# Four groups of edges in flight, a spread order of small TensorE work, and layer 0's bias on VectorE, in a graph network of four layers

### What is the reference?

```python
# x: 1024 x 512 float32; src, dst: 32768 edges, sorted by dst
x = layernorm(x + L0(x))   # L0: adj = 0/1 matrix of the links, made symmetric, plus identity; deg = row sums
                           #     D^-1/2 adj D^-1/2 @ (x @ weight) + bias
x = layernorm(x + L1(x))   # L1: three GCN convolutions W1, W2, W3 in a row; edges counted with multiplicity
x = layernorm(x + L2(x))   # L2: attention over the linked nodes; q, k, v from x; masked softmax
x = layernorm(x + L3(x))   # L3: two GCN convolutions with a relu between
```

### Which lines change?

Four things are done at once. The one-hots have four slots instead of two; they lie in the room of `adj`, which is written only after the counting. The groups' sums go to four PSUM banks instead of two, so that TensorE waits for the addition of the group four before, not two before, and VectorE makes one-hots three groups ahead. The list of units has a new order: transposes stand in twos and fours between full products, and the pieces of the one-column products `tb` and `bw` alternate with those of `u` and `g1`. `SHARE` is 1300 columns instead of 1450; what is left over is done among the transposes of the links, in the banks 0 to 3. GpSimd's eight additions of `bias0` are taken out and VectorE does them after the last `ya_lo`. Besides this, the copies to `adj` come ahead of most `ya_hi`, `w1` and `w2` change places and times of loading, and step 0 of layer 0 has no transposes within it.

```diff
-SHARE = 1450
+SHARE = 1300
+SLOTS = 4
+AHEAD = SLOTS - 1
...
-        UNITS = each("xT", 0) + xw_units(0, 3) + each("xT", 1) + xw_units(3, NB - 2)
-        UNITS += each("wqT") + each("wkT") + [("bT", 0, 0)] + xw_units(NB - 2, NB - 1)
-        UNITS += each("m") + [("tb", 0, 0), ("u", 0, 0)] + each("w1T") + xw_units(NB - 1, NB)
+        x_t, q_t, k_t, w1_t = each("xT", 0) + each("xT", 1), each("wqT"), each("wkT"), each("w1T")
+        UNITS = x_t[:4] + xw_units(0, 1) + x_t[4:6] + xw_units(1, 2) + x_t[6:] + xw_units(2, 3)
+        UNITS += q_t[:2] + xw_units(3, 4) + q_t[2:] + xw_units(4, 5) + k_t + xw_units(5, 6) + [("bT", 0, 0)]
+        UNITS += each("m")[:2] + [("tb", 0, 0), ("u", 0, 0)] + each("m")[2:]
+        UNITS += w1_t[:2] + xw_units(6, 7) + w1_t[2:] + xw_units(7, 8)
         UNITS += each("w12") + [("bw", 0, 0), ("g1", 0, 0)] + each("wf") + [("g2", 0, 0)]
...
+        ORDER = []
+        for n, (kind, _, _) in enumerate(UNITS):
+            if kind in ("tb", "bw"):
+                ORDER += [(m, k) for k in range(4) for m in (n, n + 1)]
+            elif UNITS[n - 1][0] not in ("tb", "bw"):
+                ORDER += [(n, k) for k in range(4)]
...
+        UA = max(n for n, _ in ORDER[:ALONG])
+        BEHIND = [m for m in range(ALONG, len(ORDER) - 4) if ORDER[m][0] <= UA]
+        REST = [m for m in range(ALONG, len(ORDER) - 4) if ORDER[m][0] > UA]
...
-            pool.wait_ge(rows_in, 16 * 4)
-            pool.wait_ge(unit_done, upto["xT"])
-            for j in range(NB):
-                nc.gpsimd.tensor_tensor(xs[:, j, :], xs[:, j, :], bias0[:], ALU.add).then_inc(biased, 1)
...
+                if m == REST[0]:
+                    pe.wait_ge(counted, 1)
...
-                pe.wait_ge(win_added, g + 1)
+                pe.wait_ge(win_added, max(2, g + 3 - SLOTS))
...
-                    mm = chunk((g % 2) * CPG + c, g % 2, c)
+                    mm = chunk((g % SLOTS) * CPG + c, g % SLOTS, c)
...
-            for m in range(ALONG, 4 * (NU - 1)):
+            for m in BEHIND + REST[:4]:
+                piece(m)
+            for h in range(NB):
+                turn_links(h)
+                for m in REST[4 + 2 * h:6 + 2 * h]:
+                    piece(m)
+            for m in REST[4 + 2 * NB:]:
                 piece(m)
...
+            for k in range(NB):
+                copy_adj(k)
+                if k % 2 == 0 and UA + 1 + k // 2 < NU - 1:
+                    copy_unit(UA + 1 + k // 2)
+                if 2 <= k < 2 + HALF:
+                    high0(k - 2)
...
-                one_hots(0, 0)
+                for n in range(AHEAD):
+                    one_hots(n, n)
...
+                        one_hots(q * BODY + (n + AHEAD), (n + AHEAD) % SLOTS)
+                        add_window(places[n], r * G + q * BODY + n, n % SLOTS)
...
+            dve.wait_ge(rows_in, 16 * 4)
+            dve.wait_ge(unit_done, upto["xT"])
+            for j in range(NB):
+                V.tensor_tensor(xs[:, j, :], xs[:, j, :], bias0[:], ALU.add).then_inc(biased, 1)
```

More of the change, by code:

```diff
@@ L50, in gnn_kernel @@
     SCALE = float(D) ** -0.5
-    assert D == 512 and NB == 2 * HALF and G % BODY == 0 and KEYS <= 512 and G <= P
+    assert D == 512 and NB == 2 * HALF and G % BODY == 0 and BODY % SLOTS == 0 and KEYS <= 512 and G <= P
     with ExitStack() as ctx:
@@ L75, in gnn_kernel @@
         W = D * FB * 4
-        adj = sb("adj", [P, NB, N], F32R)
+        at_adj = region(NB * N * 4)
+        adj = at("adj", at_adj, [P, NB, N], F32R)
+        hot_lo = at("hot_lo", at_adj, [P, SLOTS * CPG, P], BF16)
+        hot_key = at("hot_key", at_adj + SLOTS * CPG * P * 2, [P, SLOTS * CPG, KEYS], BF16)
         count = sb("count", [P, NB, N + WIN], U16)
@@ L98, in gnn_kernel @@
         wkt = at("wkt", r2 + 2 * W, [P, FB, D], F32)
-        w2_sb = at("w2_sb", r2 + 3 * W, [P, FB, D], F32)
-        w1_sb = at("w1_sb", r2, [P, FB, D], F32)
+        w1_sb = at("w1_sb", r2 + 3 * W, [P, FB, D], F32)
+        w2_sb = at("w2_sb", r2, [P, FB, D], F32)
         w3_sb = at("w3_sb", r2 + W, [P, FB, D], F32)
         w1t = at("w1t", r2 + 2 * W, [P, FB, D], F32)
-        w12t = at("w12t", r2, [P, FB, D], F32)
+        w12t = at("w12t", r2 + 3 * W, [P, FB, D], F32)
         ya = (at("ya_hi", r2, [P, NB, D], F32R), at("ya_lo", r2 + 2 * W, [P, NB, D], F32R))
@@ L128, in gnn_kernel @@
         r4 = region(W)
-        hot_lo = at("hot_lo", r4, [P, 2 * CPG, P], BF16)
-        hot_key = at("hot_key", r4 + 2 * CPG * P * 2, [P, 2 * CPG, KEYS], BF16)
         wv_sb = at("wv_sb", r4, [P, FB, D], F32)
@@ L243, in gnn_kernel, with ended @@
         upto = {kind: n + 1 for n, (kind, _, _) in enumerate(UNITS)}
-        def unit_bank(n):
-            return bank[:, HALF + (n % 4 if n < NU - 1 else 3), :]
+        ORDER = []
[4 more added lines that the diff above has]
+                ORDER += [(n, k) for k in range(4)]
         def weight_of(m):
-            kind = UNITS[m // 4][0]
+            kind = UNITS[ORDER[m][0]][0]
             return {"T": P, "b": D // 2, "w": D // 2 if kind == "bw" else FB * P * 2}.get(kind[-1], FB * P * 2)
+        def ended(m):
+            return sum(k == 3 for _, k in ORDER[:m])
         pieces = {}
         n, credit = 0, EARLY
-        for g in range(-1, G):
+        for g in range(-1, G - 1):
             m = n
-            while credit > 0 and m < 4 * (NU - 1):
+            while credit > 0 and m < len(ORDER) - 4:
                 credit -= weight_of(m)
@@ L266, in gnn_kernel, with unit_bank @@
         ALONG = n
-        UA = n // 4
+        UA = max(n for n, _ in ORDER[:ALONG])
+        BEHIND = [m for m in range(ALONG, len(ORDER) - 4) if ORDER[m][0] <= UA]
+        REST = [m for m in range(ALONG, len(ORDER) - 4) if ORDER[m][0] > UA]
+        assert len(BEHIND) + len(REST) == len(ORDER) - 4 - ALONG and len(REST) >= 4
+        def unit_bank(n):
+            if n == NU - 1:
+                return bank[:, HALF + 3, :]
+            return bank[:, n % 4 + (HALF if n <= UA else 0), :]
         EAGER = NB - 4
@@ L304, in _ @@
                 sp.dma_start(t[:], b.partition_broadcast(P)).then_inc(rows_in, 16)
+            sp.dma_start(w1_sb[:], wview(w1)).then_inc(w_in["1"], 16)
+            sp.wait_ge(unit_done, upto["wqT"])
             sp.dma_start(w2_sb[:], wview(w2)).then_inc(w_in["2"], 16)
             sp.wait_ge(unit_done, upto["wkT"])
-            sp.dma_start(w1_sb[:], wview(w1)).then_inc(w_in["1"], 16)
             sp.dma_start(w3_sb[:], wview(w3)).then_inc(w_in["3"], 16)
-            sp.wait_ge(counted, 1)
             sp.dma_start(wv_sb[:], wview(wv)).then_inc(w_in["v"], 16)
@@ L359, in _ @@
                                         ALU.add).then_inc(sym_set, 1)
+            for h in range(NB):
+                own = slice(h * P, (h + 1) * P)
                 pool.wait_ge(adj_copied, h + 1)
@@ L402, in piece @@
             def piece(m):
-                n, k = m // 4, m % 4
+                n, k = ORDER[m]
                 kind, f, h = UNITS[n]
@@ L492, in _ @@
                         pe.wait_ge(act_hot_set, g + 1)
-                    mm = chunk((g % 2) * CPG + c, g % 2, c)
+                    mm = chunk((g % SLOTS) * CPG + c, g % SLOTS, c)
                 mm.then_inc(win_summed, 1)
-                for m in range(*pieces[g]):
+                for m in range(*pieces.get(g, (0, 0))):
                     piece(m)
@@ L503, in _ @@
                         for n in range(BODY):
-                            pe.wait_ge(win_added, r * G + q * BODY + (n + 1))
+                            pe.wait_ge(win_added, r * G + q * BODY + (n + 3 - SLOTS))
                             for c in range(CPG):
@@ L508, in _ @@
                                     pe.wait_ge(act_hot_set, r * G + q * BODY + (n + 1))
-                                mm = chunk((n % 2) * CPG + c, n % 2, c)
+                                mm = chunk((n % SLOTS) * CPG + c, n % SLOTS, c)
                             mm.then_inc(win_summed, 1)
@@ L515, in turn_links @@
                 if h == 0:
-                    pe.wait_ge(unit_out, NU - 1)
+                    pe.wait_ge(unit_out, UA + 1)
                 if h >= 3:
@@ L637, in turn_step, with last_unit @@
                     mm.then_inc(hs_done, 1)
[L640 to L644, removed]
+            def last_unit():
+                for m in range(len(ORDER) - 4, len(ORDER)):
                     piece(m)
-            turns = {0: turn_first}
-            for k in range(1, NB - 2):
-                turns[k] = lambda h=k + 2: turn_links(h)
+                pe.wait_ge(unit_out, NU - 1)
+            turns = {0: last_unit}
             def degrees():
@@ L653, in degrees @@
                 pe.wait_ge(const_set, 2)
-                pe.wait_ge(sym_max, NB - 2)
+                pe.wait_ge(sym_max, NB)
                 pe.wait_ge(unit_out, NU)
@@ L775, in copy_unit @@
                 if kind == "w1T" and f == 0:
-                    act.wait_ge(unit_done, upto["u"])
```

(55 more changed lines are left out.)

### What did one profiled run look like?

How to read it: one execution, slowest core, us unless ns; L and a number is a source line. 1 busy time by engine, 2 the same in 40 slices (tenths; PEclk the granted TensorE clock), 3 DMA queues, 4 the chain that set the end, 5 groups by cost and what they waited for, 6 DMA issues and landing times.

```text
span 613.0 us, 6520 instructions
## 1 busy us (share of the span) xinstructions
PE 589.6 (96%) x2137; PEld 347.8 (57%) x2137; DVE 301.3 (49%) x818; ACT 178.9 (29%) x360; POOL 109.8 (18%) x120
## 2 busy tenths in 40 slices
PE   4997899999999999999999999999999999999996
PEld 3554365464667774588874544444445478448742
DVE  5989979856756703433459010333333540250055
ACT  2787568743621121111010201211113201220200
POOL 3003300000632440000125000222222170000012
PEclk9999799979999999999999999999999999999999
DMA  8603000001000000000021000000000000000012
GB/s 299 200 1 138 0 1 2 0 2 69 2 0 4 1 1 0 0 1 0 1 82 74 0 0 1 0 0 1 0 0 1 3 1 0 0 1 0 1 51 86
DMA packets 7905, 15.67 MB, mean 26 GB/s; under 512 B 433, under 2 KB 449, under 8 KB 7873
## 3 DMA queue, kind: packets, MB, share of 16 engines
q1 hardware_dynamic: 7872, 15.21, 7.1%
HBM read 13.12 MB, written 2.10 MB: 25 GB/s over the span
## 4 chain that ended last, share of the span: by engine, by line
PE 92%; DVE 3%; ACT 2%; issue 1%; DMA 0%; POOLq 0%; POOL 0%; SPq 0%; DVEq 0%; ACTq 0%
PE bank L608 17%; PE bank L563 15%; PE bank L546 14%; PE bank L716 9%; PE bank L736 9%; PE bank L481 6%; PE bank L704 4%; PE bank L455 4%; PE bank L459 2%; PE bank L463 2%; PE bank L426 2%; PE bank L445 2%; PE bank L726 1%; DVE hot_key L950 1%; PE bank L450 1%
## 5 line engine op out<-in xcount | busy, mean ns | idle before, releaser
L368 POOL TENSOR_TENSOR rstd<-veps,mhalf 128x1 f32<-128x1 f32 x32 | 24.0, 749 | 303.6 <-DVE veps L1023 303.6
L950 DVE TENSOR_SCALAR hot_key<-col_key,keyed 128x320 bf16<-128x320 int16 x256 | 70.2, 315 | 0.0
L716 PE MATMUL bank<-xt,tt 128*128 128x512 f32 x128 | 56.1, 592 | 0.0
L736 PE MATMUL bank<-vv,probt 128*128 128x512 f32 x128 | 56.1, 592 | 0.0
L608 PE MATMUL bank<-v_sb,gt 128*128 128x512 f32 x128 | 55.3, 592 | 0.0
L481 PE MATMUL bank<-hot_key,hot_lo 128*128 128x320 bf16 x256 | 48.3, 308 | 4.4 <-DVE hot_key L950 4.4
L799 ACT ACTIVATE apart<-col_lo,edge_key 128x128 bf16<-128x128 int16 x128 | 44.4, 395 | 27.5 <-PE bank L481 27.4
L481 PEld LDWEIGHTS bank<-hot_key,hot_lo 128*128 128x128 bf16 x256 | 25.5, 100 | 47.2 <-issue 22.8
L563 PE MATMUL bank<-adj,y_hi 128*128 128x512 f32 x128 | 51.7, 404 | 0.0
L563 PE MATMUL bank<-adj,y_lo 128*128 128x512 f32 x128 | 50.2, 392 | 0.0
L1030 DVE SCALAR_TENSOR_TENSOR xs<-bank,dinv,xs 128x512 f32<-128x512 f32 x24 | 17.7, 748 | 54.1 <-PE bank L608 38.4
(11 more groups left out here) (178 smaller groups left out, 955.3 us busy)
## 6 DMA issues: line engine op xcount, KB each, us to landing
w_sb<-in_L_gnn_W_dram SPq DMA_DIRECT2D x3, 1024.0 KB, 7.9
xs<-in_x_dram SPq DMA_DIRECT2D x2, 1024.0 KB, 8.4
v_sb<-in_L_gnn_W_dram SPq DMA_DIRECT2D x2, 1024.0 KB, 6.8
out_dram<-xs SPq DMA_DIRECT2D x8, 256.0 KB, 2.0
w_sb<-in_L_gnn_weight_dram SPq DMA_DIRECT2D x1, 1024.0 KB, 8.6
wq_sb<-in_L_gnn_Wq_dram SPq DMA_DIRECT2D x1, 1024.0 KB, 12.6
wk_sb<-in_L_gnn_Wk_dram SPq DMA_DIRECT2D x1, 1024.0 KB, 14.4
wv_sb<-in_L_gnn_Wv_dram SPq DMA_DIRECT2D x1, 1024.0 KB, 5.7
```

The source lines that it names most:

```text
L716: mm = pe.matmul(bank[:, 2 * (i % 2) + c, :], tt[:, k, i * P:(i + 1) * P], xt[:, k, c * D:(c + 1) * D], start=k == 0, stop=k == FB - 1)
L736: mm = pe.matmul(bank[:, 6 + i % 2, :], probt[:, i % 2, j, :], vv[:, j, :], start=j == 0, stop=j == NB - 1)
L950: V.tensor_scalar(hot_key[:, slot * CPG + c, :], col_key[:], keyed[:, 0, bass.ds(g + c * G, 1)], None, ALU.is_equal).then_inc(hot_set, 1)
```

### How long did it take before?

| | before |
|---|---|
| time, median of 3 runs | 618.04 us |
| the profiled execution | 614.78 us |
| its span in the trace | 613.0 us |
| TensorE (PE) busy | 589.6 us, 96% |
| VectorE (DVE) busy | 301.3 us, 49% |
| ScalarE (ACT) busy | 178.9 us, 29% |
| GpSimd (POOL) busy | 109.8 us, 18% |
| mean granted TensorE clock | 0.987 of full speed |
| share of the chain that ended last | PE 92%, DVE 3%, ACT 2%, issue 1% |

### Did it help?

Faster: a run takes 2.8% less time than it did.

| | before | after |
|---|---|---|
| median of the timed executions | 618.12 us (615.87 to 618.35) | 598.84 us (598.41 to 599.57) |
| ratio, with its 95% interval | | 0.9718 (0.9687 to 0.9749) |
| the profiled execution | 614.78 us | 599.57 us |
| its span in the trace | 613.0 us | 597.7 us |
| mean granted TensorE clock of the profiled execution | 0.987 | 0.997 |

What follows compares the result with a forecast made beforehand. TensorE sets the pace with VectorE close behind, and VectorE becomes the bound over the 64 groups of the counting. Terms: 8.4 + 3.0 + 2.4 - 2.5 = 11.3 us less, 618.0 - 11.3 = 606.7 us, range 601 to 612.5.

Steps and rivals of the forecast that it cites:

- GpSimd's bias slows VectorE and starves TensorE: During GpSimd's bias addition: three hot_key take 3.79 us instead of 0.72, TensorE starves, then runs at lower clock; 8.4 us saved.
- The clock falls at bw: After bw's 32 one-column instructions: TensorE at half speed for some 5.7 us; alternating with full products saves 3.0 us.
- TensorE's waits at the links: At the links: waits for copies and ya_lo, about 2.4 us, mostly go with adj copies and ya_hi made earlier.
- VectorE becomes the bound of the counting: Over the 64 groups: VectorE at about 1.72 us each; about 1 us idling plus 1.5 us jitter and last wait lost.
- Strongest rival: In the counting: VectorE's step is 2.0 us, not 1.72; TensorE idles 18 us, about 624 us; chance of slower 0.05.
- Nothing is given back later: After the changed part: all 11.3 us saved stay saved, as everything after is a chain of TensorE at 92%.

### Why the prediction had the direction right and the size wrong

The forecast was 606.7 us (601 to 612.5), 11.3 us less. Measured were 598.84 us, and by the ratio 17.4 us less, so the change was worth about one and a half times the forecast. No single part carries it. Added in turn to the kernel before (616 us), VectorE's bias brought 6.2 us (ratio 0.990), the new order of the units 6.4 us more (0.9796), and four slots with the smaller share and the spread links the last 4.8 us (0.9718), each uncertain by some 2 to 3 us. The forecast had 8.4 us for the first, 3.0 us for the second, and for the third nothing, as it set 2.4 us saved at the links against 2.5 us lost to VectorE.

**The main cause is that TensorE, which ends the kernel, lost time in four ways that its busy share of 96% hid: starved by VectorE beside GpSimd (7.1 us, with the half clock right behind it), at half clock in and after a row of one-column products (3.4 us in the trace), behind ScalarE's copies of transposes (about 1.4 us), and at the links (about 1.5 us).** These four stand at different places of the trace before and make 13.4 of the 15.3 us between the two traces; 0.8 us more is a shorter wait at the entry of layer 1, which no part of the change was shown to cause. **Two steps of the forecast failed: it took 2.5 us off for VectorE as the new bound of the counting, a cost that did not come, and it priced the new order at 3.0 us, where it brought 6.4.**

- *GpSimd's bias slows VectorE and starves TensorE: 8.4 us.* Right in mechanism, a little too large. With the bias on VectorE and nothing else changed, the same work took 25.3 us instead of 32.4, so 7.1 us, and the kernel 6.2 us less; with it back on GpSimd in the changed kernel, 6.8 us more. GpSimd's addition takes 9.82 / 8 = 1.23 us, and each of VectorE's one-hots `hot_key` took 1.26 us beside it instead of 0.24, one per addition, while the window's addition, whose first input is in PSUM, stayed at 0.48 us. The Trainium skill, "SBUF — State Buffer", section "SBUF: two separate sides", calls the port pair that VectorE and GpSimd share an exclusive lock held for a whole instruction, against VectorE's instructions in a two-port mode or with two inputs in SBUF. The one-hot that takes the length of an addition and the window's addition that does not agree with that; whether the one-hots run in such a mode the trace does not tell.
- *The clock falls at bw, one-column products in a row, and alternating them saves 3.0 us.* **This step had the mechanism right and was too small.** It priced one fall from one trace. The window, its sum, the busy time of PE, PEld, DVE, ACT and POOL, then the clock:

```profile
126.00:133.00 7.00, 7.00 (x21) 3.87 (x21) 1.76 (x7) 1.36 (x4) 0.00 (x0) 0.52 0.01 2
```

  That fall is about 6.8 us long and costs 3.4 us. But the falls move: with the bias moved alone, TensorE fell at tb, the other one-column products (83.3 to 90.1 us), at bw and after the one-partition products of the degrees, 13.6 us at half clock, which is 6.8 us lost. With the new order added, one fall of 3.4 us was left, elsewhere. Putting only the one-column products in a row again in the changed kernel cost 5.7 us, 3.4 us of it a fall at tb in the trace. Beside the experiments the kernel before ran at mean clocks c of 0.984 to 0.989, the kernel after at 0.997 to 1.000; (1 - c) x span is 8.0 us against 0.9 us on average. The difference of 7.1 us is more than the falls cost, since it counts time in which TensorE was starved or had nothing to do; in the trace of the kernel after, all of it lies at the very end. The alternation saved no work: tb and bw with their surcharge take 3.6 us each, against 3.4 and 4.0 us before. It saved the clock.
- *Left out altogether: transposes in a row wait for ScalarE.* In the kernel before, the chain runs from 46.86 to 53.84 us through copies to `wqt` and `wkt` and one-hots of ScalarE. Twelve transposes pass in 1.32 us at 48.20, but eleven need 1.59 us at 50.06, and the last five and a small one 1.65 us at 52.19, so about 1.4 us of these 7.0 us were waits:

```profile
50.06 1.75 PE L418 MATMUL bank<-ident,wk_sb 128*128 128x128 f32 x11
...
53.35 0.23 PE L423 MATMUL bank<-ident,brow 16*128 16x16 f32 x1 [0.45 <-ACT wkt L793]
```

  Spread among full products the transposes cost no wait: ScalarE's 0.57 us for a copy goes under 0.86 us of a product. So the new order brought more than its clock.
- *TensorE's waits at the links: 2.4 us.* The idle time there was about 1.5 us in the trace before (0.7 for the copy of wf, 0.7 for ya_lo, the rest small), and none after. But this part is not free to be had: with a share of 1450 columns instead of 1300, which leaves few products for the links, 4.6 us came back, and the trace shows 2.3 us of waits for `sym` and 0.95 for a copy. The smaller share is what feeds the links; the prediction took it only as a pacing of VectorE.
- *VectorE becomes the bound of the counting, 2.5 us of idling and jitter.* **This step failed.** VectorE is indeed as busy as TensorE between 20 and 40 us (20.00 of 20 us, where it had 18.35), but TensorE stayed the one that sets the pace and never idled between 14.4 and 183 us. The cost was near zero. Nor was it the four slots that kept it so: with two slots TensorE didn't wait during the counting either. That kernel took 4.1 us more, of which 1.8 us are between the two traces, in waits at the first copy of x and at the entry of layer 1. How depth saves the rest was not shown.
- *What makes the last 4.8 us.* The trace of the kernel with only the bias moved and the new order, and the one with the whole change, are also 4.8 us apart: 1.4 us are waits at the links, 1.7 us the fall that was left, 1.1 us a longer wait at the entry of layer 1, and 0.6 us one for the first copy of x. Only the first is tied to the change. The fall is not what parts the medians: at a mean clock of 1.000 the spans were 602.1 and 596.6 us. So part of this step stays open.
- *Strongest rival: VectorE's step of 2.0 us, 624 us.* Didn't come: the 64 groups with their pieces went by from 16.4 to 127.5 us, 1.74 us each; forecast was 1.72 us. But it was TensorE's work that made it so long, and not VectorE's.
- *Nothing is given back later.* Right. From the first product of layer 1 that follows the branch, both kernels run the same chain; its difference was 14.8 us at the end of the first step of layer 1 and 15.3 us at the end of the trace.
- *The sum was taken from one execution and set off from a median.* The trace before was of 614.78 us, its fastest execution, where the median was 618.0. The terms of a fast trace can't explain all that a median loses: 15.3 us lie between the traces and 17.4 us in the ratio.

### What carries over to other kernels?

An engine that is 96% busy on the chain can still lose 3%: compare its instructions' lengths with their own best, stretch by stretch, and not its busy share. Put narrow products (one column, one partition) in small pieces between full ones, for the clock, and transposes in small numbers, for the engine that copies their results, and keep some independent full products for the place where a chain of small steps has none. Before placing elementwise work on GpSimd, look at what VectorE does at that time; here it made VectorE's one-hots five times as long. An engine that becomes as busy as another does not yet slow it: with VectorE busy 20.00 of 20 us, TensorE lost nothing. And where a clock falls at different places in different executions, take its price from several of them, not from one trace, and look where the falls lie, as those in idle time cost nothing.

### What did the runs show of the hardware that was not expected?

- TensorE's granted clock fell from 2.4 to 1.2 GHz with TensorE counted busy 100% of the time. Six falls came in or right behind the 32 one-column instructions of tb or bw, with at most the four products of one group between them (at tb at 83.3 us with the bias alone and at 68.1 us with the columns in a row, at bw at 126.3 us before and at 124.2 us with the bias alone), or after 16 one-partition products of the degrees (at 182.2 us with the bias alone and at 177.7 us with the share of 1450). In the five traces in which the one-column products alternated with full ones the clock stayed at 1.00 there. Of two such places in one kernel sometimes only one fell. Three more falls came while TensorE was starved (61 us, before), in the waits for `sym` (146.8 us, share of 1450), and 1 us behind a wait of 1.9 us at the entry of layer 1 (189.8 us, with the bias moved and the new order). The Trainium skill, "TensorE: Matmul & The Clock Gate", section "What's actually happening", has the same two levels and ties them to how busy TensorE has been. The traces agree with the levels (1.00 and 0.50); before the first six falls the profile has TensorE fully busy, and what set these stretches apart was the kind of product.
- Eight additions of 128x512 float32 took GpSimd 1.23 us each and VectorE 0.68 to 0.95 us each.
- The wait of TensorE at the entry of layer 1, behind a branch, was 0.8 to 2.6 us among these kernels and not always tied to an instruction of another engine; what sets it was not tried.
